# A two-layer transformer kernel: the boundary to the experts in two token parts, and a reordered routing chain

### What is the reference?

```python
x = L0_attn_x                                    # (4, 512, 128), float32
xn = _layernorm(x)
x = x + attention0(xn) + experts0(xn)            # 16 heads of 8; top 2 of 8 experts
xn = _layernorm(x)
# attention1: key_scores = xn @ Wks + bks picks, causally, 64 keys of each token by top_k;
# softmax over those 64 alone.  ffn1: down(silu(gate(xn)) * up(xn)), operands in 4-bit blocks of 16
x = x + attention1(xn) + ffn1(xn)
```

### What was edited?

- The input of batch 1 gets a room of its own (`xs` becomes two buffers), is loaded at the start, normalized by VectorE right behind batch 0, and turned and projected inside the first turn's last expert, into the banks `g_ps` and `u_ps`.
- The first attention's first exponentials no longer wait for the following batch's split keys; that wait stands at the first `turn_out0`.
- The last token block of layer zero's attention output is separated from the first three (`PARTS`): copy, transposes, division, turned heads, output projection and addition each run once for blocks 0 to 2 and once for block 3, in banks of their own (`out_blocks`, `heads_banks`, `att_banks`).
- Layer one's statistics and the loading of Silu's table move to the end of the turn, `result1` goes behind them, and layer one's transposes (`xT1`) stand ahead of the first expert's transposes (`expert_turn0`), with the key scores' product ahead of `expert_out0`.
- The routing chain: the key scores are transposed ahead of the values' product, the values' addition (`values_own1`) moves to expert 2's second half, and the rank products no longer wait for the values. GpSimd's addition of the bias (`x1b`) waits for the masks. The rounded keys' float32 copy on ScalarE is dropped; VectorE takes the difference from PSUM (`split_keys1`).
- Of the next batch's score tiles, 3 instead of 5 stand at the boundary (`EDGE`); the other two move into the experts.

```diff
-CHAIN = (("xT1", 0), ("in1", 1), ("values_in1", 1), ("turn_scores1", 1), (("ahead1", 0), 1),
-         (("ahead1", 1), 3), (("ahead1", 2), 4), (("ahead1", 3), 5), ("ranks1", 6), ("split_q1", 6),
+CHAIN = ((("ahead1", 0), 1),
+         (("ahead1", 1), 3), (("ahead1", 2), 4), (("ahead1", 3), 5), ("values_own1", 5), ("ranks1", 6), ("split_q1", 6),
...
-MAX0_BY_HALF = (0,0,0,0,0,0,0,1,1,1,1,1,0,1,1,1)
+MAX0_BY_HALF = (0,1,0,0,0,0,0,1,1,1,1,1,1,1,1,1)
-EDGE = 5
+EDGE = 3
...
-    add("statistics1", ("expert_mul0", (0, 0)), ("expert_mul0", (0, 1)), "normalize1")
+    add(("expert_mul0", (0, 0)), "normalize1", ("expert_mul0", (0, 1)))
...
-                add(("expert_turn0", e))
-                if e == 0 and not first:
-                    maxima0(MAX0_FIRST)
+                if e:
+                    add(("expert_turn0", e))
+                else:
+                    add("xT1")
+                    add(("expert_turn0", 0))
+                    maxima0(0 if first else 2)
+                    add("in1")
+                    add(("expert_out0", 0))
+                    add("turn_scores1", "values_in1")
+                if e == EXPERTS - 1 and first:
+                    add("xTn")
             elif e:
                 add(("expert_out0", e))
+                if e == EXPERTS - 1 and first:
+                    add("queriesn")
...
-    add("negate0", ("ffn_in1", 0), "turn_maxima0", ...
-    if first:
-        add("statisticsn", "normalizen", "xTn", "inn")
-    add("splitn", ("ffn_mul1", 3))
+    add("negate0", ("ffn_in1", 0), "turn_maxima0")
+    if first:
+        add("split_qn", "keysn", "split_kn")
...
-    add(("ffn_out1", 2), ("values0", 14), ("values0", 15), ("copy_out0", 3), ("ffn_turn1", 3))
-    next_maxima0(2)
-    add(("turn_out0", 3), ("ffn_out1", 3), ("divide0", 3))
-    next_maxima0(1)
-    add("result1", "turn_heads0")
-    next_maxima0(EDGE)
-    add("valuesn", "out0", ("expert_inn", (0, 0)), ("expert_inn", (0, 1)), "att0")
+    add(("ffn_out1", 2), ("values0", 14), ("copy_out0", 3))
+    next_maxima0(1)
+    add(("values0", 15), ("copy_out0", 4), ("turn_out0", 3), ("turn_out0", 4), ("divide0", 3), ("divide0", 4))
+    next_maxima0(1)
+    add(("turn_heads0", 0), ("turn_heads0", 1))
+    next_maxima0(EDGE)
+    add(("out0", 0), ("out0", 1), "preload0", ("ffn_turn1", 3), "valuesn", ("expert_inn", (0, 0)), ("ffn_out1", 3),
+        ("expert_inn", (0, 1)), ("att0", 0), ("att0", 1), "moments0", "result1")
...
+        def entry_banks(b):
+            return (g_ps, u_ps) if b == 1 else (score_banks[0], score_banks[1])
+        def out_blocks(n):
+            return (range(NB) if n < 3 else PARTS[n - 3]), (score_banks[0] if n == 4 else g_ps)
+        heads_banks = (score_banks[1], score_banks[0])
+        att_banks = (o_ps[:, :], score_banks[1])
...
             def values_in0(b, previous):
...
                     pe.wait_ge(exp_done[0], at(exp_done[0], previous, EXPS0))
+                    pe.wait_ge(onT_ready[0], at(onT_ready[0], previous, 2))
...
             def expert_out(b, previous, e):
...
                     pe.wait_ge(x1_ready, at(x1_ready, previous, 1))
+                    if previous:
+                        pe.wait_ge(result_ready, at(result_ready, previous - 1, 1))
...
             def exp_tiles0(b, j, following, s):
...
-                        if following is not None:
+                        if following is not None and j is not None:
                             pe.wait_ge(k_split[0], at(k_split[0], following, 1))
...
+            def split_keys1(b):
+                high, middle, low = [kparts[1][:, s, :] for s in SLOT_K]
+                dve.wait_ge(k_rounded[1], at(k_rounded[1], b, 1))
+                for a, w, c in KEY_RUNS:
+                    last = nc.vector.scalar_tensor_tensor(kf[:, a:a + w], scores[0][:, c:c + w], bk1[:, 0:1], high[:, a:a + w],
+                                                          ALU.add, ALU.subtract)
...
-            for a, w, c in ((0, 384, 0), (384, 320, 512)):          # round_keys, on ScalarE
-                nc.scalar.activation(kf[:, a:a + w], scores[0][:, c:c + w], ACT.Identity, bias=bk1[:, 0:1])
...
+                    elif name == "preload0":
+                        nc.scalar.activation(unused[:, :], zero[:, :], ACT.Silu)
...
-                        if i is None:                               # ranks1, on GpSimd: x1b
-                            pool.wait_ge(srow_ready, at(srow_ready, b, 1))
+                        pool.wait_ge(maskB_ready, at(maskB_ready, b, 1))
                         pool.wait_ge(x1_ready, at(x1_ready, b, 1))
```

More of the change, by code:

```diff
@@ L217, in schedule @@
     maxima0(len(MAX_TILES0))
-    add("negate0", ("ffn_in1", 0), "turn_maxima0", ("ffn_in1", 1), ("ffn_mul1", 0), ("ffn_in1", 2), ("ffn_mul1", 1), ("ffn_in1", 3), ("ffn_mul1", 2))
+    add("negate0", ("ffn_in1", 0), "turn_maxima0")
     if first:
-        add("statisticsn", "normalizen", "xTn", "inn")
-    add("splitn", ("ffn_mul1", 3))
+        add("split_qn", "keysn", "split_kn")
+    add(("ffn_in1", 1), ("ffn_mul1", 0), ("ffn_in1", 2), ("ffn_mul1", 1), ("ffn_in1", 3), ("ffn_mul1", 2))
+    if not first:
+        add("splitn")
+    add(("ffn_mul1", 3))
     add("routen")
@@ L364, in build @@
         zero = sb("zero", [P, 1])
-        xs = sb("xs", [P, NB, C])
+        unused = sb("unused", [P, 1])
+        xs = [sb(f"xs{n}", [P, NB, C]) for n in range(2)]
         stats = [sb(f"stats{n}", [P, NB, 6]) for n in range(2)]
@@ L463, in build @@
         waited = sig("waited", 0)
+        stat_step = [sig(f"stat_step{n}", 2) for n in range(2)]
         vec_step = [sig(f"vec_step{n}", VEC_STEPS[n]) for n in range(3)]
-        x_loaded = sig("x_loaded", 16)
+        x_loaded = [sig("x_loaded_even", 16), sig("x_loaded_odd", 16)]
         var_ready = pair("var_ready", 1)
@@ L491, in build @@
         pv_done = pair("pv_done", 16, NB)
[L492 to L497, removed]
+        o_copied = pair("o_copied", 5, 4)
+        oT_psum = pair("oT_psum", 5, 4)
+        o_normed = pair("o_normed", 5, 4)
+        onT_psum = pair("onT_psum", 2, 1)
+        onT_ready = pair("onT_ready", 2, 1)
+        att_psum = pair("att_psum", 2, 1)
         later_zeroed = sig("later_zeroed", EXPS0)
@@ L687, in turn @@
                     stack_keys1(j)
-                if n is not None:
+                if n is not None and n > 1:
                     sp.wait_ge(moe_added, at(moe_added, i, 1))
@@ L773, in turn_out, with turn_heads, project_out, turn_heads0 @@
                 pe.wait_ge(o_copied[l], at(o_copied[l], b, n + 1))
-                if n:
+                if n == 4:
+                    pe.wait_ge(exp_done[0], at(exp_done[0], b, EXPS0 - 3))
+                elif n:
                     pe.wait_ge(o_normed[l], at(o_normed[l], b, n))
-                transposes([g_ps[:, blk(t)] for t in range(NB)], [oraw[n % 2][:, blk(t)] for t in range(NB)],
+                blocks, bank = out_blocks(n) if l == 0 else (range(NB), g_ps)
+                transposes([bank[:, blk(t)] for t in blocks], [oraw[min(n, 3) % 2][:, blk(t)] for t in blocks],
                            cf("ident32"), oT_psum[l])
-            def turn_heads(b, l):
-                pe.wait_ge(o_normed[l], at(o_normed[l], b, 4))
+            def turn_heads(b):
+                pe.wait_ge(o_normed[1], at(o_normed[1], b, 4))
                 transposes([u_ps[:, blk(t)] for t in range(NB)], [on[:, t, :] for t in range(NB)],
-                           cf("ident32"), onT_psum[l])
-            def project_out(b, l, w):
-                pe.wait_ge(onT_ready[l], at(onT_ready[l], b, 1))
+                           cf("ident32"), onT_psum[1])
+            def project_out(b, w):
+                pe.wait_ge(onT_ready[1], at(onT_ready[1], b, 1))
                 for t in range(NB):
                     last = nc.tensor.matmul(y_ps[:, blk(t)], onT[:, blk(t)], w[:, :], start=True, stop=True)
-                last.then_inc(att_psum[l], 1)
+                last.then_inc(att_psum[1], 1)
+            def turn_heads0(b, part):
+                pe.wait_ge(o_normed[0], at(o_normed[0], b, 4 + part))
+                if part == 0:
+                    pe.wait_ge(exp_done[0], at(exp_done[0], b, EXPS0 - 2))
+                transposes([heads_banks[part][:, blk(t)] for t in PARTS[part]], [on[:, t, :] for t in PARTS[part]],
+                           cf("ident32"), onT_psum[0])
+            def project_out0(b, part):
+                pe.wait_ge(onT_ready[0], at(onT_ready[0], b, part + 1))
+                for t in PARTS[part]:
+                    last = nc.tensor.matmul(att_banks[part][:, blk(t)], onT[:, blk(t)], wout0[:, :], start=True, stop=True)
+                last.then_inc(att_psum[0], 1)
             def project_in0(b, i, j):
@@ L796, in project_in0, with queries_in0, keys_in0 @@
                     pe.wait_ge(exp_done[1], at(exp_done[1], j, EXPS1))
[L797 to L800, removed]
+                queries_in0(b)
+                keys_in0(b)
+            def queries_in0(b):
```

(69 more changed lines are left out.)

128 lines of the change are left out of this document (68 added, 60 removed).

### What did one profiled run look like?

How to read it: one execution, slowest core, us unless ns; L and a number is a source line. 1 busy time by engine, 2 the same in 40 slices (tenths; PEclk the granted TensorE clock), 3 DMA queues, 4 the chain that set the end, 5 groups by cost and what they waited for, 6 DMA issues and landing times.

```text
span 617.4 us, 11648 instructions
## 1 busy us (share of the span) xinstructions
PE 523.1 (85%) x4469; PEld 350.9 (57%) x4469; DVE 453.1 (73%) x1150; ACT 272.5 (44%) x510; POOL 114.3 (19%) x212
## 2 busy tenths in 40 slices
PE   4898598898788979899788979899878989676797
PEld 3787234687555625677555734677645734345565
DVE  3699596787886688677878579677887475489981
ACT  4331385443134478344024459544133369332163
POOL 3620154100030046100030017210030026310000
PEclk9899688999899979899999979999989989968999
DMA  6520111014000012103300011202300000005000
GB/s 187 155 52 19 55 49 55 2 51 134 19 3 3 4 52 59 62 1 113 89 3 3 2 55 52 69 2 78 106 2 4 2 4 2 18 0 183 3 3 18
DMA packets 20518, 27.31 MB, mean 44 GB/s; under 512 B 3312, under 2 KB 19184, under 8 KB 19312
## 3 DMA queue, kind: packets, MB, share of 16 engines
q1 hardware_dynamic: 18880, 25.80, 13.8%
q10 hardware_dynamic: 1584, 0.79, 0.4%
HBM read 18.25 MB, written 7.93 MB: 42 GB/s over the span
## 4 chain that ended last, share of the span: by engine, by line
PE 50%; DVE 28%; issue 10%; ACT 7%; DMA 2%; POOL 2%; SPq 1%; ACTq 0%; DVEq 0%; POOLq 0%
DVE negm L1555 5%; PE o_ps L924 5%; PE gu_ps L831 4%; PE scores L907 4%; DVE negm L1478 4%; PE y_ps L850 3%; PE scores L1066 3%; PE scores L1049 2%; PE scores L883 2%; PE gu_ps L750 2%; ACT probs L1826 2%; PE o_ps L1095 2%; PE scores L1054 2%; PE o_ps L750 2%; DVE hb L1468 2%
## 5 line engine op out<-in xcount | busy, mean ns | idle before, releaser
L1980 POOL TENSOR_SCALAR_AFFINE_SELECT probs<-probs 128x128 f32<-128x128 f32 (+2 forms) x176 | 70.0, 406 | 136.4 <-ACT probs L1787 131.1
L1787 ACT ACTIVATE probs<-scores 128x512 f32<-128x512 f32 (+1 forms) x176 | 84.5, 576 | 18.8 <-PE scores L907 18.8
L1478 DVE TENSOR_REDUCE negm<-scores 128x1 f32<-128x512 f32 (+3 forms) x113 | 67.7, 640 | 20.8 <-PE scores L885 19.7
L1826 ACT ACTIVATE probs<-scores 128x1024 f32<-128x1024 f32 x44 | 44.7, 1024 | 74.2 <-PE scores L1070 65.2
L831 PE MATMUL gu_ps<-wgu,xnT 128*128 128x256 f32 x224 | 60.0, 394 | 1.2 <-issue 1.2
L1555 DVE TENSOR_REDUCE negm<-scores 128x4 f32<-128x768 f32 (+1 forms) x56 | 54.0, 991 | 8.5 <-PE scores L1054 7.4
L907 PE MATMUL scores<-qs,ks 99*128 99x512 bf16 (+3 forms) x256 | 50.6, 328 | 10.0 <-DVE kparts L1403 7.4
L1772 ACT ACTIVATE sg<-gu_ps 128x256 f32<-128x256 f32 x56 | 21.5, 384 | 64.9 <-PE gu_ps L831 62.0
L924 PE MATMUL o_ps<-probs,vaug 128*16 128x128 f32 (+3 forms) x512 | 48.8, 478 | 1.6 <-ACT oraw L1739 1.2
L907 PEld LDWEIGHTS scores<-qs,ks 99*128 99x128 bf16 x256 | 23.1, 102 | 39.6 <-ACT probs L1787 23.8
L1468 DVE SCALAR_TENSOR_TENSOR hb<-sg,wtok,gu_ps 128x128 f32<-128x128 f32 x112 | 33.4, 342 | 15.6 <-ACT sg L1772 14.7
(11 more groups left out here) (248 smaller groups left out, 1058.0 us busy)
## 6 DMA issues: line engine op xcount, KB each, us to landing
dq<-qparts SPq DMA_DIRECT2D x8, 384.0 KB, 2.5
dk<-kparts SPq DMA_DIRECT2D x4, 528.0 KB, 2.9
ks<-dk SPq DMA_DIRECT2D x4, 528.0 KB
dk<-kparts SPq DMA_DIRECT2D x4, 384.0 KB, 2.5
qs<-dq SPq DMA_DIRECT2D x8, 192.0 KB
qs<-dq SPq DMA_DIRECT2D x12, 128.0 KB
ks<-dk SPq DMA_DIRECT2D x8, 192.0 KB
qs<-dq SPq DMA_DIRECT2D x4, 384.0 KB
```

The source lines that it names most:

```text
L1478: nc.vector.tensor_reduce(negm[0][:, qb, heads[0]:heads[0] + k], src, AX.X, ALU.max, negate=True).then_inc(max_done[0], 1)
L1787: nc.scalar.activation(half_probs(n)[:, 0:w], score_banks[n % 4][:, 0:w], ACT.Exp, scale=SCALE).then_inc(exp_done[0], 1)
L1826: nc.scalar.activation(probs[n % RING][:, :], scores[score_tiles1(last_turn).index(("exp1", n)) % 2][:, :], ACT.Exp, scale=SCALE).then_inc ...
L1980: nc.gpsimd.affine_select(diagonal, diagonal, [[0, len(heads)], [1, P]], ALU.is_ge, 0.0, base=0, channel_multiplier=-1).then_inc(later_zer ...
```

### What were the times without the change?

| | before |
|---|---|
| median of 3 runs | 618.28 us (615.93 to 622.73) |
| profiled execution, its own time | 619.13 us |
| its span in the profile | 617.4 us |
| mean granted TensorE clock, share of full speed | 0.945 |
| TensorE busy | 523.1 us, 85% of the span |
| VectorE busy | 453.1 us, 73% |
| ScalarE busy | 272.5 us, 44% |
| GpSimd busy | 114.3 us, 19% |
| chain that ended last, by engine | PE 50%, DVE 28%, issue 10%, ACT 7%, DMA 2%, POOL 2% |

### What was predicted before the run?

It took the chain through in-order TensorE's waits for other engines as the bound, not its 85% busy share. Gains 6.0 + 9.3 + 3.0 + 2.65 = 21 us, a third expected back, left 14: 604 us, 8 in 10 between 595 and 613.

### What happened to the run time?

The edit saved 0.86% of the run time.

The changed kernel takes 613.05 us (median of 13 runs, 610.22 to 614.95) against 618.7 us (615.82 to 622.91) for the kernel before. The ratio is 0.9914, with a 95% interval of 0.9889 to 0.994: faster by 0.9%, where 604 us was forecast.

A forecast was written before the change was run, and what follows sets the result against it.

The forecast's parts named there:

- the first boundary: Before the first attention's exponentials' product: start at 68.8 instead of 74.81 us, no longer awaiting the next batch's split keys; about 6.0 us.
- the four later boundaries: Near 110, 250, 395 and 535 us: gains of 3.0, 4.65, 4.65 and about 2.65 us.
- a third of its whole sum: Expected back from 21 us, leaving 14: TensorE-filled expert stage, two score tiles moved into it per batch, split steps' fixed costs twice.
- The output product of the first expert: At the inner boundaries, 1.06 us: behind layer one's input transposes before, behind the scores' product after; counted in the 4.65 us each.
- the wait of 1.65 us behind layer one's last addition: At the inner boundaries near 250 and 395 us: heads' transposes wait 1.65 us, saved because that addition now comes last.
- the normalization of layer one: At the inner boundaries: 2.06 us beside GpSimd's addition, 1.12 us alone; moving that addition far back saves 0.94 us.
- the third boundary: The inner boundary near 395 us, forecast to gain 4.65 us, like the one near 250 us.
- The splitting of the last token block: At the inner boundaries: the last block alone ends the chain, estimated to save 1.0 us over several steps.
- a filled expert stage: Reason for the third expected back: TensorE fills the expert stage; no separate size given.
- two more score tiles: Reason for the third expected back: two score tiles move into the expert stage per batch; no separate size given.
- fixed costs paid twice: Reason for the third expected back: each split step pays its fixed cost twice; no separate size given.
- The strongest way to the other side: Four boundaries: new banks delay next batch's values and first expert's input products, some 3 us each; 624 us. Slower by over 1%: 0.07.

### Why was the prediction wrong in size?

The main cause: the change is faster by the first boundary alone, and what the four later boundaries gain is lost again in the three expert stages and the last turn. With the first boundary put back and all else of the change left in, the kernel takes 1.0028 (0.9993 to 1.0063) of the time before; with it, 0.9914 (0.9889 to 0.994). The kernel with it put back had a lower granted clock behind the experts in its trace (0.80 in each turn), which made those stretches 3.4 us longer, so a few us of what the other parts bring can be hidden there.

- **The first boundary, forecast at 6.0 us:** right in mechanism. The first attention's exponentials started once the next batch's keys were split, at 74.81 us; now they start when the negated maxima have landed, at 67.02 us, 7.8 us earlier. With that boundary put back they start at 73.38 us, 6.4 us later than with it. The forecast let the transfer of the maxima (3.14 us) begin when its issue (1.84 us) was over; in the changed kernel it takes 2.17 us in the chain, from 64.81 us on, which is 0.6 us before the issue ends.
- **The step that failed: what is left of the later boundaries.** The forecast counted 15 us for the four of them (3.0, 4.65, 4.65 and 2.65) and took back a third of its whole sum, 7 us; so 8 us were to be left behind the first boundary. In the traces 0.5 us is left: the stretches that hold these boundaries became 10.0 us shorter (1.4, 3.8, 3.0 and 1.8), and 9.5 us came back in the expert stages and the last turn. Two terms were mis-sized, as the next two points say.
- **The output product of the first expert, counted as 1.06 us saved a boundary, was no saving:** TensorE executes it either way, and only its place changed. This is 2.7 us of the 10.0 and of the 9.5. What else was forecast there did happen: the wait of 1.65 us behind layer one's last addition went, and the normalization of layer one takes 1.11 us and not 2.06, now that GpSimd adds nothing beside it. The Trainium skill's page "GPSIMD Engine Reference", section "Specifications", says that GpSimd and VectorE share their interfaces to on-chip memory; the two durations agree with it. But the third boundary was nearly filled by TensorE afterwards (17.49 of 18 us busy, 16.40 of 19 before), so a wait that vanishes there brings no more than the idle time that it ended. The splitting of the last token block, an estimate of 1.0 us a boundary in the forecast, was not undone alone, so no run shows its worth.
- **What came back had other causes, for the most part, than the forecast gave for its third** (a filled expert stage, two more score tiles, fixed costs paid twice). The forecast priced each step at the place that it left and took its new place for free, and three of them stand on a path there. GpSimd's addition was put behind the masks, but the addition of the experts' sum overwrites what it reads and waits for it: 0.6 us a turn. The values' addition was put into a run of VectorE steps without a pause between key comparisons and ranks: 0.6 us a turn. The difference of the rounded keys was given to VectorE, and TensorE's next product waits for it 1.67 us where it waited 0.40 us for ScalarE: 0.5 us a turn at the end of the stage. Putting all three back makes each expert stage 35.6 us long, from 37.3 (34.6 in the kernel before, which has the first expert's output product, 0.9 us, ahead of the stage and not in it), and the kernel takes 606.36 us, 0.9782 (0.9725 to 0.9839) of the time before. With the two score tiles alone put back at the boundary the expert stage is 0.6 us shorter and the next stretch 0.9 us longer, and the kernel took 614.28 us, 0.9879 (0.9801 to 0.9957).
- **What the forecast did not have: the granted clock behind the expert stages.** TensorE pauses there, for 1.3 us in the kernel before and 1.9 us in the kernel after, and some 10 us later for 1.75 us in both. The granted clock of the 17 us from the experts' sum on is 0.90 in each turn before, and 0.80, 0.90 and 0.90 after, that is, for part of them at 1.2 and not 2.4 GHz; the same four products take 0.63 us there where they take 0.39 at the full clock. From the experts' sum to layer one's first exponentials the kernel after is only 1.2 us slower than the kernel before, over three turns, so the clock is a small part of what the forecast missed by. With GpSimd's addition put behind the normalization alone, the clock is 1.00 in all three turns of the trace, and these stretches take 4.2 us less than in the kernel after, beside the 1.8 us of the waits, and the kernel takes 606.82 us, 0.9796 (0.9717 to 0.9875) of the time before.
- **The strongest way to the other side**, that new bank assignments hold back the next batch's products, did not come about at the third boundary: TensorE was busier there than before.

Three things stay open. First, what sets the clock: the kernel before has pauses of 1.3 and 1.75 us and a clock of 0.90, and so has the kernel with all three steps put back (no faster than with GpSimd's addition put back alone, though its expert stages are 1.0 us shorter); with that addition alone put back the pauses are the same and the clock stayed full in the trace, but one of its four executions had a mean clock as low as the changed kernel's and took 611.82 us. So it is not shown that moving the addition keeps the clock up. Second, the last turn, 1.35 us longer than before: the product behind the difference of the rounded keys waits 3.27 us there where it waited 0.80 us, and with the keys' copies put back that turn is 1.2 us shorter, but it is also 0.9 us shorter with GpSimd's addition put back alone. Third, the two spans differ by 8.3 us where the medians differ by 5.65: the profiled execution of the changed kernel was one of its shorter ones. Its first turn's experts ended at 58.3 us, and at 62.0 to 62.1 us in four of the kernels built from it. All of that stands already at the first score tile: TensorE starts it at 27.76 us without a wait in the one, and at 31.5 us after a wait of 2.0 to 2.2 us in the four; what ended that wait is not settled.

### What carries over to other kernels?

When a step is moved off one path, price it where it lands: ask who waits for its result and who waits to overwrite what it reads, and whether the engine has idle time at the new place. A boundary's gain counts only up to the point where the engine that holds the chain is full there (17.49 of 18 us here), and behind it one looks at the same two marks before and after, since a gain at one of them can be gone at the next. Undoing the one part whose gain is certain shows at once whether the other parts are worth anything.

### What was not expected of the hardware?

An addition of 1.26 us on GpSimd, for which VectorE waited 0.5 us, was worth about 7 us of 613 when moved (ratio 0.9914 before the move, 0.9796 behind it, the latter's interval 0.9717 to 0.9875). In the traces 4.2 us of that stand where TensorE's granted clock differs: 0.80 to 0.90 of the full one over 17 us behind the experts, and 1.00 once the pause there was 1.3 and not 1.9 us long. The same pause of 1.3 us went with 0.90 in the kernel before, so its length alone does not decide. The Trainium skill's page "TensorE: Matmul & The Clock Gate", section "HAM oscillation — how this bites in real kernels", tells of a kernel that falls back to the lower clock through pauses between groups of products; the granted clock here agrees in kind (0.80 and 0.90), with no pause of TensorE in these stretches longer than 2 us, shorter than the waits in its example.
